# A transformer tower on one core: expert choice and places in two batches, angles in whole turns, a third-degree head-norm step, engines resequenced

### Which function is being tuned?

```python
# 1. embedding: five table rows and two time vectors, then a layer norm
emb = word + seg + posi + modal + npi + [sin(t*w + b), t*w0 + b0](age) + ...(delays)
h = layer_norm(emb) * gamma + beta
# 2. attention, 12 heads of 16; q and k are RMS-normed per head
q, k, v = heads(layernorm(h) @ qkv_w.T + qkv_b)
h = h + softmax(rms(q) @ rms(k).T / 4) @ v @ proj_w.T + proj_b
# 3. top-1 mixture of 16 experts, at most 64 tokens per expert and sequence
x = layernorm(h); normed = x * rsqrt(mean(x*x) + 1e-6) * ln_w
probs = softmax(normed @ w_router); expert = argmax(probs)
place = cumsum(onehot(expert), axis=sequence)       # kept when place <= 64
y = relu(normed @ wi[expert]) @ wo[expert] if kept else normed
out = h + x + max(probs) * y
```

### Which lines change?

The argmax and place of a token are no longer found per pair. ScalarE copies each pair's logits to SBUF and VectorE takes their maximum; the index, place and slot are found for the first twelve sequences at once (begun two turns before the last) and for the last four at the end. Lists are then scattered eight, four and four at a time. The time vectors' weights are divided by 2π once, so the reduction of the sine's argument falls from two ScalarE and three VectorE operations per sequence to one of each. Three Newton steps of the head norm (9 operations) become a third-degree and a second-degree step (7). The dummy matmuls of `keep_busy` fall from 6 and 6 per turn to 4 and 4. The head of a turn is moved on every engine.

```diff
+        FILL_A, FILL_B = 4, 4
+        BATCHES = ((0, NSEQ - 4), (NSEQ - 4, 4))
...
+            def enlist(b, first, past):
+                pool.wait_ge(sem("token_all"), 1)
+                pool.wait_ge(sem("lists0"), 16)
+                pool.wait_ge(sem("dest"), b + 1)
+                for n in range(first, past):
+                    G.indirect_dma_start(
+                        out=lists, out_offset=bass.IndirectOffsetOnAxis(ap=slot_all[:, n:n + 1], axis=0),
+                        in_=token_all[:, n:n + 1], in_offset=None, bounds_check=BT * NLISTS - 1, oob_is_err=False,
+                    ).then_inc(sem("listed"), 16)
...
-                S.activation(turns[u], a, ACT.Identity, scale=1.0 / TWO_PI, bias=round_up[:, 0:1]).then_inc(sem("turn0"), 1)
-                act.wait_ge(sem("turn0"), 2 * i + u + 1)
-                S.activation(turns[u], turns[u], ACT.Identity, bias=round_down[:, 0:1]).then_inc(sem("turn1"), 1)
+                S.activation(turns[u], a, ACT.Identity, bias=round_up[:, 0:1]).then_inc(sem("turn0"), 1)
...
-                S.activation(a[:, :, 0:T2V], r[:, :, 0:T2V], ACT.Sin).then_inc(sem("sin"), 1)
+                S.activation(a[:, :, 0:T2V], r[:, :, 0:T2V], ACT.Sin, scale=-TWO_PI_BELOW).then_inc(sem("sin"), 1)
...
+            def copy_logits(i):
+                for u, n in seqs(i):
+                    act.wait_ge(sem("p_logit"), n + 1)
+                    S.copy(logit_all[:, bass.ds((n + 1) * NE - NE, NE)], psum_m[u][:, LG:LG + NE]).then_inc(sem("logits"), 1)
...
-                    S.activation(cols(small[u], EXPS, NE), psum_m[u][:, LG:LG + NE], ACT.Exp,
+                    S.activation(cols(small[u], EXPS, NE), logit_all[:, bass.ds((n + 2) * NE - 2 * NE, NE)], ACT.Exp,
...
+            in_turns = vectors[:, 0:4, 0:T2V]
+            V.tensor_scalar(in_turns, in_turns, 1.0 / TWO_PI, None, ALU.mult).then_inc(sem("in_turns"), 1)
...
-                    x = a[u][:, :, 0:T2V]
-                    dve.wait_ge(sem("turn1"), n + 1)
-                    V.scalar_tensor_tensor(x, r[u][:, :, 0:T2V], -TWO_PI_HI, x, ALU.mult, ALU.add).then_inc(sem("turn2"), 1)
-                for u, n in seqs(i):
                     x, y = a[u][:, :, 0:T2V], r[u][:, :, 0:T2V]
-                    dve.wait_ge(sem("turn2"), n + 1)
-                    V.scalar_tensor_tensor(y, y, -TWO_PI_LO, x, ALU.mult, ALU.add).then_inc(sem("turn3"), 1)
-                for u, n in seqs(i):
-                    y = r[u][:, :, 0:T2V]
-                    dve.wait_ge(sem("turn3"), n + 1)
-                    V.tensor_scalar(y, y, PI_BELOW, -PI_BELOW, ALU.min, ALU.max).then_inc(sem("reduced"), 1)
+                    dve.wait_ge(sem("turn0"), n + 1)
+                    V.scalar_tensor_tensor(y, y, -ROUND, x, ALU.add, ALU.subtract).then_inc(sem("reduced"), 1)
...
-                for k in range(3):
-                    V.scalar_tensor_tensor(w, y, -0.5, y, ALU.mult, ALU.mult).then_inc(sem("newton"), 1)
-                    dve.wait_ge(sem("newton"), 9 * i + 3 * k + 1)
-                    V.tensor_tensor(w, w, v, ALU.mult).then_inc(sem("newton"), 1)
-                    dve.wait_ge(sem("newton"), 9 * i + 3 * k + 2)
-                    V.scalar_tensor_tensor(y, w, 1.5, y, ALU.add, ALU.mult).then_inc(sem("newton"), 1)
-                    if k < 2:
-                        dve.wait_ge(sem("newton"), 9 * i + 3 * k + 3)
+                def newton(step, ins):
+                    ins.then_inc(sem("newton"), 1)
+                    dve.wait_ge(sem("newton"), 7 * i + step)
+                newton(1, V.tensor_tensor(w, y, y, ALU.mult))
+                newton(2, V.tensor_tensor(w, w, v, ALU.mult))
+                newton(3, V.scalar_tensor_tensor(w, w, -10.0 / 3.0, w, ALU.add, ALU.mult))
+                newton(4, V.scalar_tensor_tensor(y, w, 5.0, y, ALU.add, ALU.mult))
+                newton(5, V.scalar_tensor_tensor(w, y, -9.0 / 128.0, y, ALU.mult, ALU.mult))
+                newton(6, V.tensor_tensor(w, w, v, ALU.mult))
+                V.scalar_tensor_tensor(y, w, 1.5, y, ALU.add, ALU.mult).then_inc(sem("newton"), 1)
...
+            def greatest(i):
+                dve.wait_ge(sem("logits"), 2 * i + 2)
+                V.tensor_reduce(top_all[:, bass.ds((i + 1) * 2 - 2, 2)],
+                                logit_all[:, bass.ds((i + 1) * 2 * NE - 2 * NE, 2 * NE)].rearrange("p (n e) -> p n e", e=NE),
+                                AX, ALU.max).then_inc(sem("top"), 1)
+                dve.wait_ge(sem("top"), i + 1)
+                V.tensor_scalar(both(NEGTOP), top_all[:, bass.ds((i + 2) * 2 - 4, 2)], -1.0, None, ALU.mult).then_inc(sem("negtop"), 1)
+            def probability(i):
+                for u, n in seqs(i):
                     dve.wait_ge(sem("zsum"), n + 1)
+                    V.reciprocal(row[u][:, 2 * D:2 * D + 1], cols(small[u], ZSUM, 1)).then_inc(sem("rp"), 1)
+            route_steps = [0]
+            def routed(ins):
+                route_steps[0] += 1
+                ins.then_inc(sem("route"), 1)
+                dve.wait_ge(sem("route"), route_steps[0])
+            def choose(b):
+                n0, k = BATCHES[b]
+                logits = logit_all[:, n0 * NE:(n0 + k) * NE].rearrange("p (n e) -> p n e", e=NE)
+                every = expert_iota[:, :].unsqueeze(1).broadcast_to([P, k, NE])
+                equal, masked = (route[:, j, 0:k * NE].rearrange("p (n e) -> p n e", e=NE) for j in range(2))
+                best = best_all[:, n0:n0 + k]
+                dve.wait_ge(sem("top"), (n0 + k) // 2)
+                dve.wait_ge(sem("ident"), 7)
+                routed(V.tensor_tensor(equal, logits, top_all[:, n0:n0 + k].unsqueeze(2).broadcast_to([P, k, NE]), ALU.is_equal))
+                routed(V.scalar_tensor_tensor(masked, equal, -64.0, every, ALU.mult, ALU.add))
+                routed(V.tensor_reduce(best, masked, AX, ALU.min))
+                V.scalar_tensor_tensor(onehot16[:, n0:n0 + k, :], every, -64.0, best.unsqueeze(2).broadcast_to([P, k, NE]),
+                                       ALU.add, ALU.is_equal).then_inc(sem("oneh16"), 1)
+            def count(b):
+                n0, k = BATCHES[b]
+                nth, counts = (psum_m[u][:, NE:NE + k * NE].rearrange("p (n e) -> p n e", e=NE) for u in range(2))
+                firsts_b, shifted, base = (x[:, 0:k * NE] for x in (firsts[:, n0 * NE:(n0 + k) * NE], route[:, 0, :], route[:, 1, :]))
+                by_expert = shifted.rearrange("p (e n) -> p e n", n=k)
+                over = route[:, 2, 0:k * NE].rearrange("p (n e) -> p n e", e=NE)
+                dve.wait_ge(sem("p_prio"), b + 1)
+                routed(V.tensor_scalar(by_expert[:, :, 1:k], counts[:, 0:k - 1, :].rearrange("p n e -> p e n"), float(CAP), None, ALU.min))
+                if b == 0:
+                    routed(V.memset(by_expert[:, :, 0:1], 0.0))
+                else:
+                    routed(V.tensor_copy(by_expert[:, :, 0], total[:, :]))
+                dve.wait_ge(sem("firsts"), 2 * len(BATCHES))
+                routed(V.tensor_tensor_scan(base, firsts_b, shifted, 0.0, ALU.mult, ALU.add))
+                V.scalar_tensor_tensor(total[:, :], counts[:, k - 1, :], float(CAP), base.rearrange("p (e n) -> p e n", n=k)[:, :, k - 1],
+                                       ALU.min, ALU.add).then_inc(sem("total"), 1)
+                routed(V.tensor_scalar(over, nth, float(CAP), BIG, ALU.is_gt, ALU.mult))
+                V.tensor_tensor(over, over, nth, ALU.add).then_inc(sem("placed"), 1)
+            def place(b):
+                n0, k = BATCHES[b]
+                base = route[:, 1, 0:k * NE].rearrange("p (e n) -> p n e", n=k)
+                at = route[:, 2, 0:k * NE].rearrange("p (n e) -> p n e", e=NE)
+                before = route[:, 0, 0:k * SPLIT].rearrange("p (n j) -> p n j", j=SPLIT)
+                pos, part = pos_all[:, 0, 0:k], pos_all[:, 1, 0:k]
+                dve.wait_ge(sem("placed"), b + 1)
+                routed(V.tensor_tensor(at, at, base, ALU.add))
+                dve.wait_ge(sem("oneh16"), b + 1)
+                routed(V.tensor_tensor(at, at, onehot16[:, n0:n0 + k, :], ALU.mult))
+                routed(V.tensor_reduce(pos, at, AX, ALU.add))
+                routed(V.tensor_tensor(before, list_edge[:, :].unsqueeze(1).broadcast_to([P, k, SPLIT]),
+                                       pos.unsqueeze(2).broadcast_to([P, k, SPLIT]), ALU.is_lt))
+                routed(V.tensor_reduce(part, before, AX, ALU.add))
+                routed(V.tensor_scalar(pos, pos, float(NLISTS), 64.0 * SPLIT - NLISTS, ALU.mult, ALU.add))
+                routed(V.scalar_tensor_tensor(pos, part, 1.0 - BT * NLISTS, pos, ALU.mult, ALU.add))
+                V.scalar_tensor_tensor(slot_all[:, n0:n0 + k], best_all[:, n0:n0 + k], float(SPLIT), pos,
+                                       ALU.mult, ALU.add).then_inc(sem("dest"), 1)
...
+            unrouted(NPAIR - 1)
...
+            def places(b):
+                n0, k = BATCHES[b]
```

(7 more changed lines are left out.)

### What does the profiler show before the change?

The page is one execution under the profiler, slowest core; times in us unless marked ns, Lnnn a source line. Parts: engine busy times, 40 slices in busy tenths (PEclk is TensorE's granted clock), DMA queues, the critical chain, the costliest instruction groups (busy, mean ns, idle before and its releaser), DMA issues.

```text
span 453.9 us, 9441 instructions
## 1 busy us (share of the span) xinstructions
PE 342.6 (75%) x3240; PEld 241.7 (53%) x3240; DVE 288.1 (63%) x988; ACT 200.0 (44%) x405; POOL 205.9 (45%) x249
## 2 busy tenths in 40 slices
PE   0006597988788898988989874205999999999991
PEld 0003375866668667667677663202555566656551
DVE  6455674977989779677575663772466665556630
ACT  1323354865776657567347362101333333333330
POOL 6385425245355553453111203215366667676530
PEclk9999758958899569598599986555999999999996
DMA  5225802011514315115032354992011112122100
GB/s 139 68 52 161 239 8 66 1 35 37 158 35 129 97 35 153 38 35 156 1 102 56 99 164 133 307 286 74 23 54 47 49 52 60 44 62 60 47 4 0
DMA packets 33589, 38.21 MB, mean 84 GB/s; under 512 B 6480, under 2 KB 30777, under 8 KB 33556
## 3 DMA queue, kind: packets, MB, share of 16 engines
q1 hardware_dynamic: 25940, 24.58, 19.3%
q0 software_dynamic: 7040, 12.63, 10.8%
q10 hardware_dynamic: 576, 0.59, 0.4%
HBM read 31.36 MB, written 7.21 MB: 85 GB/s over the span
## 4 chain that ended last, share of the span: by engine, by line
PE 53%; DVE 16%; ACT 8%; DMA 8%; issue 6%; POOL 5%; SPq 1%; POOLq 0%; DVEq 0%; ACTq 0%
PE psum L1239 11%; PE psum L1040 8%; PE psum L1218 8%; PE psum L1041 7%; PE psum L1223 4%; POOL weights L363 4%; PE psum L1230 4%; DMA token_rows<-shared 3%; ACT shared L528 2%; PE psum L1034 2%; DMA blk_token<-expert_lists,blk_entry 2%; DVE guard L799 1%; DMA expert_lists<-tok_col,slot_i 1%; PE psum L1210 1%; DVE weights L792 1%
## 5 line engine op out<-in xcount | busy, mean ns | idle before, releaser
L987 DVE COPY shared<-weights 128x1152 f32 x96 | 69.2, 764 | 20.0 <-issue 11.0
L431 POOL DMA_INDIRECT tower_out<-shared,oidx x24 | 36.6, 1525 | 40.5 <-DVE shared L1001 36.6
L1239 PE MATMUL psum<-shared 128*64 128x192 f32 x576 | 52.1, 330 | 0.9 <-ACT shared L617 0.9
L1239 PEld LDWEIGHTS psum<-shared 128*64 128x64 f32 x576 | 39.2, 137 | 19.4 <-issue 13.8
L1040 PE MATMUL psum<-shared,weights 96*128 96x192 f32 (+1 forms) x96 | 43.1, 541 | 3.6 <-ACT weights L485 3.6
L371 POOL TENSOR_TENSOR small<-small,eps_of 128x2 f32<-128x2 f32 x32 | 8.8, 276 | 74.1 <-DVE small L717 48.0
L381 POOL DMA_INDIRECT expert_lists<-tok_col,slot_i x16 | 16.6, 1038 | 54.0 <-DVE slot_i L887 51.6
L1001 DVE SCALAR_TENSOR_TENSOR shared<-psum,shared 128x192 f32<-128x192 f32 x24 | 10.0, 418 | 46.6 <-PE psum L1239 46.6
L1041 PE MATMUL psum<-shared,weights 97*128 97x192 f32 (+1 forms) x96 | 39.6, 504 | 0.0
L1218 PE MATMUL psum<-shared 128*64 128x384 f32 x192 | 37.6, 514 | 0.5 <-ACT shared L609 0.5
L613 ACT ACTIVATE shared<-psum 128x768 f32<-128x768 f32 x24 | 19.5, 812 | 38.4 <-PE psum L1223 38.4
(11 more groups left out here) (172 smaller groups left out, 826.2 us busy)
## 6 DMA issues: line engine op xcount, KB each, us to landing
weights<-in_wo SPq DMA_DIRECT2D x16, 576.0 KB, 5.9
weights<-in_wi SPq DMA_DIRECT2D x32, 192.0 KB, 4.1
weights<-in_wi SPq DMA_DIRECT2D x32, 96.0 KB, 4.4
token_rows<-shared SPq DMA_DIRECT2D x14, 192.5 KB, 2.5
tower_out<-shared SPq DMA_DIRECT2D x14, 96.0 KB, 1.8
vectors<-in_vectors SPq DMA_DIRECT2D x1, 672.0 KB, 4.8
token_rows<-shared ACTq DMA_DIRECT2D x2, 192.5 KB, 7.7
blk_token<-expert_lists,blk_entry POOLq DMA_INDIRECT x24, 2.4
```

Source lines behind the costliest of these rows:

```text
L431: G.indirect_dma_start(out=out, out_offset=bass.IndirectOffsetOnAxis(ap=oidx[q % 2][:, :], axis=0), in_=res[q % 2], in_offset=None, bounds ...
L987: V.tensor_copy(w_now[q % 2][k][:, lo:hi], weights[:, bass.ds(at[k] + lo, hi - lo)]).then_inc(sem(("wi_now", "wo_now")[part]), 1)
L1239: last = T.matmul(psum[q % 2][k * BT:(k + 1) * BT, 3, 0:D], hidT[:, c * P + k * BT:c * P + (k + 1) * BT], w_now[q % 2][k][:, WI_COLS + c * ...
```

### What were the times without the change?

| what | value |
|---|---|
| time, median of 3 runs | 456.4 us (448.46 to 459.57) |
| profiled execution | 455.69 us, span 453.9 us |
| TensorE busy / VectorE / ScalarE / GpSimd | 342.6 / 288.1 / 200.0 / 205.9 us |
| chain that ended last | PE 53%, DVE 16%, ACT 8%, DMA 8%, issue 6%, POOL 5% |
| 160 to 193 us of the span (about one steady pair) | PE 30.86, DVE 25.59, ACT 20.15, POOL 15.31 us busy; granted clock 0.71 |
| 226 to 259 us (last pairs) | PE 28.42, DVE 22.42, ACT 17.44, POOL 4.86 us busy; granted clock 1.00 |
| 320 to 454 us (second phase) | PE 123.47 of 134.00 us busy; granted clock 0.97 |

### Faster or slower?

The kernel now needs 7.5% less time.

The changed kernel takes 421.09 us (415.15 to 429.33, 10 runs) where the kernel before takes 456.62 us (448.46 to 463.47, 10 runs). The ratio is 0.9254, with a 95% interval of 0.9131 to 0.9376: 35.5 us less by the medians. Both kernels scatter by some 2 to 3% between executions.

A forecast was written before the change was run, and what follows sets the result against it. A loop through all engines over one PSUM set was taken to set the first phase's pace. 25 us saved, about 5 us off for added work, and the angle and filler work gave net 21 to 23 us: 434 us, between 420 and 449.

The forecast's parts named there:

- Some 8 us of stream: VectorE's stream per pair: choosing, placing, sine reduction and Newton operations removed, some 8 us net, not all on the path.
- steady pair: Pairs before the second phase, one every 30.7 us before the change: expected to take 26 to 27 us each.
- the ends: Two or three pairs at the ends of the first phase: expected to become 1.5 us shorter.
- The loop it named: First phase: QKV, head norm, guard and exponential over one PSUM set, with VectorE's work of other pairs inside, set the pace.
- The angles: VectorE's sine reduction per pair: two of three operations removed, 1.4 us; two Newton operations were entered separately at 0.5 us.
- the angle and filler work: Named without its own size after about 5 us of added work, where the net is put at 21 to 23 us.
- The tail: Added work: 3 us for twelve sequences in turns 5 and 6; at the end two scatters, 1.28 us each, and 1 us.
- The strongest way to the other side: Eight scatters hold GpSimd about 10 us and norms come later: pace near 30 us, 460 us; no chance of its own.

### Why the prediction held, and which terms were off

The forecast was 434 us, between 420 and 449, with a saving of 21 to 23 us; 421.09 us lies just inside. The range was wide enough for terms that were off, and that is part of why it held.

**The main cause.** The turns became shorter because VectorE, whose operations run one after the other in the program's order, has less to do in each of them, and because the engines' order was changed with it; each counts, as the runs show that put one of them back. With the old angles and Newton steps in the changed kernel it took 439.35 us in place of 421.09 us, and with the old order 435.7 us. With 18 small steps of VectorE per turn, for whose results nobody waits, added to the first of these, it took 460.59 us (with its loops unrolled as well): occupying VectorE alone costs some 21 us. With the routing done per pair in the new order, the old angles and Newton steps, and the next attention waiting for the count, TensorE waited 28.2 us in four turns for the count alone, and the kernel took 480.93 us.

In the new order the attention's division stands on VectorE behind the angles and the head norm of other pairs. TensorE waited for it 2.7 us in seven times in the changed kernel, 12.3 us in six with the old angles and Newton steps, and 21.5 us in six with the small steps too (from 60 to 230 us of the span): some half of what each of the two added to the time.

That wait is not what the change itself saved. In the kernel before, the angles came behind the division, and TensorE waited for it 5.4 us in six times:

```profile
PE psum L1034 <- DVE shared L811: 5.4, 6, 1.7
```

Of the 37.8 us between the first and the last QKV, TensorE's idle time gave 3.8 us and its busy time 34.1 us (178.0 to 144.0 us), at a granted clock of 0.93 in place of 0.80 and with 76 matmul records fewer, 48 of them dummies (18.6 to 14.1 us). The chain that ended last passed through VectorE for about 73 us before and 34 us after, so TensorE was mostly busy with other work while the chain ran through VectorE. Why the clock was higher with less work on VectorE, no run shows.

**"Some 8 us of stream" removed per pair, not all on the path: right in kind.** The turns fell by 5.4 us on average, from 29.3 to 23.9 us. The forecast had 26 to 27 us for a steady pair, 4.3 us less for five, 1.5 us less for two or three at the ends, and 25 us saved in all; it was 37.8 us. The loop it named, from one QKV over the exponential to the next QKV in the same PSUM banks, stands in the chain after the change too (an exponential ends at 159.74 us, the next QKV starts at 160.76 us). The steady pairs were nearly right: the four turns in the middle became 5.0 us shorter each, from 30.1 to 25.1 us. The term that was off is the ends: the first two turns and the last became 6.0 us shorter each, 18.0 us in place of some 4 us, with granted clocks of 0.93 to 1.00 in place of 0.71 to 0.87. The forecast took the last turns of before, 23.8 us, as nearly a floor because they had a full clock and no embedding. Those turns still had routing per pair and the old head norm; the turn with the same loads took 21.64 us after.

**The angles: about right.** They and the Newton steps were entered at 1.9 us per pair. Alone in the old kernel they were worth 11.7 us, 1.5 us per pair; in the new order, where they stand directly ahead of the attention's division, 18.3 us, 2.3 us per pair. The two are not told apart, since the first has an interval of 4 to 23 us. The forecast seems to count the angles twice, in the 8 us of stream and again where it sets the angle and filler work off against what was added.

**The order was not priced.** With everything but the order changed, the kernel took 435.7 us; the order gave the other 14.6 us. The forecast had named the new order only as a danger. The order doesn't pay by itself in the one form that was tried: with the old work in the new order, the next attention waiting for each pair's count, the kernel took 480.93 us, 26 us more than before. So the parts do not simply add up.

**The clock was not priced.** The forecast names the low clock of the steady turns and has no term for it. Of the four turns in the middle, those of before took 30.7 to 31.6 us at a granted clock of 0.72 to 0.79 and 27.2 us at 0.92; those after took 28.07 us at 0.79, 25.63 us at 0.87, 23.90 us at 0.96 and 22.92 us at 1.00. So at like clock a turn is some 2.5 to 3.5 us shorter. The rest of the 5.0 us, 1.5 to 2.5 us per turn by an estimate from these turns, goes with more time at the high level. With 20 more dummies per turn, which held the clock at 0.92, the old kernel took 462.72 us: the loop came out as before, since the dummies took 30.4 us more and the other work 27.4 us less. A clock bought with dummies brought nothing here; a clock that comes without them may well be a good part of the gain, and no run holds the work fixed and changes the clock alone. The four dummies that the change took out per turn were not run alone either; in proportion to that run's 7.8 us they are worth some 1.6 us, an estimate.

**The tail: right, then given back.** The forecast put 3 us on the batch of twelve, and two more scatters at 1.28 us each and 1 us of small operations on the end. That sums to 6.6 us and not to the 5 us it gave. The last scatter was issued 22.3 us after the start of the last attention before (270.77 to 293.03) and 25.5 us after it now (234.15 to 259.70), 3.3 us later, close to the 3.6 us for the end. But reading the lists took 4.00 in place of 6.89 us, and the first block came only 0.4 us later. Why that read was shorter was not tried. TensorE waited 2.0 us for the batch of twelve, and the last QKV to the last attention took 1.9 us longer.

**The strongest way to the other side did not come.** The danger named was that eight scatters in a row on GpSimd and later norms would keep the pace near 30 us. The turns took 23.9 us. Eight scatters did hold GpSimd for 10.0 us, and the last pair's third norm followed at once; the variance that it reads had been ready for 0.2 us at most. The chain there shows the store of the rows, not GpSimd. Timeline of GpSimd after the change:

```profile
231.83 1.04 POOL L383 DMA_INDIRECT expert_lists<-token_all,slot_all  x1 [4.77 <-DVE slot_all L909]
...
240.89 0.98 POOL L383 DMA_INDIRECT expert_lists<-token_all,slot_all  x1 [0.30 <-issue]
241.86 0.24 POOL L373 TENSOR_TENSOR small<-small,eps_of 128x2 f32<-128x2 f32 x1
242.17 0.72 POOL L375 TENSOR_TENSOR small<-small,mhalf 128x2 f32<-128x2 f32 x1
```

### What carries over to other kernels?

Where several stages of a pipeline share in-order engines, count for each turn what stands in a queue ahead of the operation that the next engine waits for; here work put back into that stretch cost time although VectorE was busy for only 62 to 65% of the span. Side results that come back to the loop, like places of a routing, can be taken out of the turn and done for many at once. Price an order and a removal together: here the new order with the old work, in the form tried, was slower than the old kernel, by 26 us. And look at what the busiest engine's own time does: here it fell with the granted clock, by more than its waits did.

### What was not expected of the hardware?

Dummy matmuls raised the granted clock from 0.80 to 0.92 and the loop came out the same (204.5 against 205.4 us), as their own time balanced it: between the first and the last QKV the dummies took 49.0 in place of 18.6 us, the rest of TensorE's work 132.0 in place of 159.4 us.

The time of small VectorE operations grows far less than their size: choosing for two sequences (128x32) took 0.19 us per operation, for twelve (128x192) 0.36 us. The timeline of the kernel that routes each pair by itself, one operation for two, and that of after, two for twelve:

```profile
167.40 0.19 DVE L872 TENSOR_TENSOR shared<-shared 128x32 f32<-128x32 f32 x1
...
209.02 0.36 DVE L866 TENSOR_TENSOR shared<-shared 128x192 f32<-128x192 f32 x1
209.42 0.36 DVE L867 SCALAR_TENSOR_TENSOR shared<-shared,expert_iota 128x192 f32<-128x192 f32 x1
```

The Trainium skill, "VectorE: DVE Perf Modes", on the TRN2 errata, says that an instruction on SBUF pays a fixed cost besides one per element; six times the elements for about twice the time agrees.
